# Layer norm variances as rows by four column tiles, spread by DMA, with eight PSUM banks in one pool

### What does this kernel compute?

```python
def _layer(x, wqkv, qs, ksc, wo, lg, lb, w1, b1, w2, b2):
    h = shift_token(x)
    qkv = h @ wqkv
    ...
    o = local_attention(q, k, v)
    x = x + o @ wo
    h = shift_token(x)
    mu = h.mean(-1, keepdims=True)
    var = h.var(-1, keepdims=True)
    h = (h - mu) / jnp.sqrt(var + 1e-05) * lg + lb
    h = h @ w1 + b1
    a, g = jnp.split(h, 2, axis=-1)
    h = a * jax.nn.gelu(g, approximate=False)
    x = x + h @ w2 + b2
    return x

x = L0_attn_input
xn = _layernorm(x, axis=-1)
x = x + _L0_attn_ref(xn, ...) + _L0_ffn_ref(xn, ...)
```

### Which lines change?

The variance matmul swaps its operands: 128x32 weights of 1/128 and the squares as data, for each token tile in a column tile of its own, so that tile t's variances lie as a row of 128 tokens, repeated on partitions 32t to 32t+31. The logarithm, exponential and Newton steps then run on 128x128 elements. Four DMAs on SyncE's queue read one row each and write it to all 128 partitions of `RSTDS`; the four matmuls of the spread are gone. The eight PSUM banks form one pool, from which doubles take an aligned pair and singles any bank. `PERIOD` and all of `TIMES` are new, so every engine's list of steps has another order.

```diff
-PERIOD = 16232
+PERIOD = 16490
...
-    "proj_a": (22115,),
-    "add_att": (22370,),
-    "wo": (15899, 24671),
-    "add_wo": (16221, 24895),
-    "centre": (16318, 25091),
-    "copy_h": (16557, 25661),
-    "var": (16780, 25783),
-    "guess_h": (17157, 25884),
-    "newton_h": (17234, 26062),
-    "spread": (17303, 26201),
-    "norm_h": (17500, 26402),
-    "up": (17693, 17699, 17854, 26646, 26712, 27157),
-    "gelu": (17839, 17903, 17932, 26844, 27039, 27509),
-    "hid": (17839, 18019, 18083, 26857, 27423, 27894),
-    "down": (18110, 29649),
-    "add_down": (18184, 30388),
-    "final": (31344,),
-    "final_add": (31893,),
-    "store": (46433,),
...
+    "proj_a": (29888,),
+    "add_att": (31061,),
+    "wo": (18066, 27065),
+    "add_wo": (18481, 27678),
+    "centre": (18596, 27698),
+    "copy_h": (18693, 27742),
+    "var": (18708, 28004),
+    "guess_h": (19102, 28440),
+    "newton_h": (19166, 28548),
+    "spread": (19188, 28927),
+    "norm_h": (19944, 29157),
+    "up": (20523, 20246, 20212, 29434, 29607, 29843),
+    "gelu": (20592, 20321, 20242, 29442, 29654, 30005),
+    "hid": (20852, 20602, 20451, 29677, 29842, 30378),
+    "down": (20940, 30846),
+    "add_down": (21211, 31185),
+    "final": (32328,),
+    "final_add": (32564,),
+    "store": (44476,),
 }
 
 
 ENGINE_STEPS = {
-    "sync": ("load",),
+    "sync": ("load", "spread"),
     "tensor": ("turn_x", "turn_rx", "q_a", "k_a", "v_a", "proj_qk", "proj_v", "turn_k", "turn_q", "scores", "turn_lo", "turn_hi",
...
-DOUBLE_BANKS, SINGLE_BANKS = ("double0", "double1"), ("single0", "single1", "single2", "single3")
-BANKS = DOUBLE_BANKS + SINGLE_BANKS
+BANKS = 8
 DOUBLES = ("scores", "proj_qk", "up")
...
-        count, fills, free_from = dict.fromkeys(BANKS, 0), dict.fromkeys(BANKS, 0), dict.fromkeys(BANKS, -1)
+        count, fills, free_from, last = [0] * BANKS, [0] * BANKS, [-10 ** 9] * BANKS, [None] * BANKS
         for key in self.steps["tensor"]:
             name, i, k = key
             if name == "values" and not opens_output(k) or name not in EMPTIED_BY and name != "values":
                 continue
-
-            bank = min(DOUBLE_BANKS if name in DOUBLES else SINGLE_BANKS, key=lambda n: free_from[n])
-            free_from[bank] = i * PERIOD + emptied_at(name, k)
-            count[bank] += 1
-            fills[bank] += name != "values"
-            self.turn[key] = (bank, count[bank], fills[bank])
+            n = self.pair_of_banks(free_from) if name in DOUBLES else self.one_bank(free_from, i * PERIOD + TIMES[name][k])
+            taken = range(n, n + (2 if name in DOUBLES else 1))
+            after = sorted({last[m] for m in taken} - {None})
+            count[n] += 1
+            fills[n] += name != "values"
+            self.turn[key] = (n, after, count[n], fills[n])
+            for m in taken:
+                free_from[m], last[m] = i * PERIOD + emptied_at(name, k), (n, count[n])
+
+    @staticmethod
+    def pair_of_banks(free_from):
+
+        return min(range(0, BANKS, 2), key=lambda n: max(free_from[n:n + 2]))
+
+    @staticmethod
+    def one_bank(free_from, now):
+
+        return min(range(BANKS), key=lambda n: (2 if free_from[n] > now else free_from[n ^ 1] <= now, free_from[n]))
...
-        MEAN = sb("MEAN", [P, 1])
+        MEAN = sb("MEAN", [P, SLOT])
...
-        HGUESS, HHALF, HRSTD = sb("HGUESS", [P, TILES]), sb("HHALF", [P, TILES]), sb("HRSTD", [P, TILES])
+        HGUESS, HRSTD = sb("HGUESS", [P, P]), sb("HRSTD", [P, P])
+        RSTDS = sb("RSTDS", [P, TILES, P])
...
-        bank = {name: ctx.enter_context(nc.psum_tensor("ps_" + name, [P, 1024 if "double" in name else 512], F32))
-                for name in BANKS}
-
-        filled = {n: sem("filled_" + n) for n in BANKS}
-        emptied = {n: sem("emptied_" + n) for n in BANKS}
+        two_banks = [ctx.enter_context(nc.psum_tensor(f"ps{n}", [P, 1024], F32)) for n in range(BANKS // 2)]
+
+        filled = [sem(f"filled{n}") for n in range(BANKS)]
+        emptied = [sem(f"emptied{n}") for n in range(BANKS)]
...
+        def bank(name, i, k=0):
+
+            n = plan.turn[name, i, k][0]
+            return two_banks[n // 2][:, 0:1024] if name in DOUBLES else two_banks[n // 2][:, n % 2 * 512:n % 2 * 512 + 512]
+
         def take(e, name, i, k=0):
 
-            n, count, _fills = plan.turn[name, i, k]
+            for n, count in plan.turn[name, i, k][1]:
+                e.wait_ge(emptied[n], count)
+            return bank(name, i, k)
+
+        def full(e, name, i, k=0):
+            n, _after, _count, fills = plan.turn[name, i, k]
+            e.wait_ge(filled[n], fills)
+            return bank(name, i, k)
+
+        def taken(e, name, i, k=0):
+
+            n, _after, count, _fills = plan.turn[name, i, k]
             e.wait_ge(emptied[n], count)
-            return bank[n]
-
-        def full(e, name, i, k=0):
-            n, _count, fills = plan.turn[name, i, k]
-            e.wait_ge(filled[n], fills)
-            return bank[n]
-
-        def taken(e, name, i, k=0):
-
-            n, count, _fills = plan.turn[name, i, k]
-            e.wait_ge(emptied[n], count + 1)
 
         def fills(name, i, k=0):
...
+                elif name == "spread":
+                    taken(sp, "var", i, k)
+                    sp.wait_ge(hidden_ready, plan.number["spread", i, k])
+                    for t in range(TILES):
+                        sp.dma_start(RSTDS[:, t, :], HRSTD[SLOT * t:SLOT * t + 1, None, :].to_broadcast([1, P, P])).then_inc(
+                            rstds_spread, 16)
...
                 elif name == "guess_h":
                     b = full(act, "var", i, k)
-                    act.activation(b[:, 4:8], b[:, 0:4], ACT.Ln, bias=EPS_C[:, 0:1]).then_inc(hvar_ln, 1)
+                    act.activation(b[:, P:2 * P], b[:, 0:P], ACT.Ln, bias=EPS_C[:, 0:1]).then_inc(hvar_ln, 1)
+                    old = plan.before("guess_h", i, k, 1)
+                    if old:
+                        taken(act, "var", *old)
                     act.wait_ge(hvar_ln, nth("guess_h", i, k))
-                    act.activation(b[:, 8:12], b[:, 4:8], ACT.Exp, scale=-0.5)
-                    act.activation(HGUESS[:, :], b[:, 4:8], ACT.Exp, scale=-0.5).then_inc(hrstd_guess, 1)
+                    act.activation(HGUESS[:, :], b[:, P:2 * P], ACT.Exp, scale=-0.5).then_inc(hrstd_guess, 1)
...
-                    dve.scalar_tensor_tensor(out=HHALF[:, :], in0=b[:, 8:12], scalar=-0.5, in1=HGUESS[:, :],
+                    dve.scalar_tensor_tensor(out=b[:, P:2 * P], in0=b[:, 0:P], scalar=EPS, in1=HGUESS[:, :],
+                                             op0=ALU.add, op1=ALU.mult).then_inc(hrstd_step, 1)
+                    dve.wait_ge(hrstd_step, n + 1)
+                    dve.scalar_tensor_tensor(out=b[:, 2 * P:3 * P], in0=b[:, P:2 * P], scalar=-0.5, in1=HGUESS[:, :],
                                              op0=ALU.mult, op1=ALU.mult).then_inc(hrstd_step, 1)
-                    dve.wait_ge(hrstd_step, n + 1)
-                    dve.scalar_tensor_tensor(out=b[:, 16:20], in0=b[:, 0:4], scalar=EPS, in1=HHALF[:, :],
-                                             op0=ALU.add, op1=ALU.mult).then_inc(hrstd_step, 1)
                     dve.wait_ge(hrstd_step, n + 2)
-                    dve.scalar_tensor_tensor(out=HRSTD[:, :], in0=b[:, 16:20], scalar=1.5, in1=HGUESS[:, :],
+                    dve.wait_ge(rstds_spread, 16 * TILES * plan.number["newton_h", i, k])
+                    dve.scalar_tensor_tensor(out=HRSTD[:, :], in0=b[:, 2 * P:3 * P], scalar=1.5, in1=HGUESS[:, :],
                                              op0=ALU.add, op1=ALU.mult).then_inc(empties("var", i, k), 1)
                 elif name == "norm_h":
-                    b = full(dve, "spread", i, k)
+                    dve.wait_ge(rstds_spread, 16 * TILES * nth("spread", i, k))
                     taken(dve, "centre", i, k)
-                    dve.tensor_tensor(HC_[:, :], b[:, :], HC_[:, :], ALU.mult).then_inc(empties("spread", i, k), 1)
+                    dve.tensor_tensor(HC_[:, :], RSTDS[:, :, :].rearrange("p t n -> p (t n)"), HC_[:, :], ALU.mult).then_inc(
+                        hidden_ready, 1)
...
-                        ins = pe.matmul(b[:, t:t + 1], HSQ[:, tokens(t)], MEAN[:, :], start=True, stop=True)
+                        ins = pe.matmul(b[SLOT * t:SLOT * t + SLOT, 0:P], MEAN[:, :], HSQ[:, tokens(t)], start=True, stop=True,
+                                        tile_position=(0, SLOT * t))
                     if (i, k) == (0, 0):
                         ins = fold_bias(b)
                     ins.then_inc(fills("var", i, k), 1)
-                elif name == "spread":
-                    taken(pe, "var", i, k)
-                    b = take(pe, "spread", i, k)
-                    for t in range(TILES):
-                        ins = pe.matmul(b[:, tokens(t)], HRSTD[:, t:t + 1].to_broadcast([P, P]), IDENT, start=True, stop=True)
```

(88 more changed lines are left out.)

### What does the profiler show before the change?

One profiled execution on the slowest core, in us unless ns is written; L12 is line 12 of the kernel. 1 busy time (PEld: TensorE's weight loads), 2 busy tenths in 40 slices (PEclk: granted clock), 3 DMA queues, 4 the chain that ended last, 5 costly groups with the idle time before them and its releaser, 6 DMA issues.

```text
span 1051.0 us, 29693 instructions
## 1 busy us (share of the span) xinstructions
PE 998.7 (95%) x10972; PEld 636.2 (61%) x10972; DVE 809.0 (77%) x1360; ACT 789.2 (75%) x2810; POOL 690.6 (66%) x683
## 2 busy tenths in 40 slices
PE   4999999999999999999999999999999999999986
PEld 2565566656666565765757556665666656576462
DVE  5776987868877788778887698786897778876842
ACT  3686768878688686976778786887868868697651
POOL 5765885569755797458955688556975579745650
PEclk9899999999999999999999999999999999999988
DMA  6000000000000000000000000000000000000000
GB/s 195 2 2 1 2 1 2 13 2 1 2 12 12 1 2 2 12 12 2 2 2 20 4 1 2 2 22 2 2 2 12 12 2 2 2 13 2 1 2 21
DMA packets 14936, 10.69 MB, mean 10 GB/s; under 512 B 3490, under 2 KB 14028, under 8 KB 14796
## 3 DMA queue, kind: packets, MB, share of 16 engines
q1 hardware_dynamic: 10572, 6.70, 2.2%
q10 hardware_dynamic: 4224, 2.10, 0.7%
HBM read 6.70 MB, written 2.10 MB: 8 GB/s over the span
## 4 chain that ended last, share of the span: by engine, by line
PE 65%; DVE 13%; ACT 10%; issue 7%; POOL 5%; POOLq 0%; DVEq 0%
PE ps_single L990 9%; PE ps_double L1067 8%; PE ps_double L917 8%; ACT PROB L591 7%; PE ps_double L963 7%; PE ps_single L1041 5%; PE ps_single L1074 4%; DVE NMAX L767 4%; DVE AN L745 3%; PE ps_single L930 3%; PE ps_double L953 3%; PE ps_single L1024 3%; PE ps_single L1014 2%; PE ps_single L923 2%; ACT SQ L553 2%
## 5 line engine op out<-in xcount | busy, mean ns | idle before, releaser
L591 ACT ACTIVATE PROB<-ps_double,NMAX 128x128 f32<-128x128 f32 (+1 forms) x1024 | 388.0, 417 | 55.9 <-DVE NMAX L767 50.2
L506 POOL TENSOR_TENSOR PROB<-PROB,RSUM 128x1024 f32<-128x1024 f32 x160 | 302.2, 1895 | 193.2 <-DVE RSUM L780 193.2
L591 ACT ACTIVATION_READ_ACCUMULATOR PROB<-ps_double,NMAX 128x1 f32 x1024 | 236.1, 231 | 0.0
L767 DVE TENSOR_REDUCE NMAX<-ps_double 128x8 f32<-128x1024 f32 (+1 forms) x160 | 195.0, 1218 | 49.1 <-PE ps_double L963 26.0
L990 PE MATMUL ps_single<-CONST,PROB 128*128 128x128 f32 x1280 | 186.3, 279 | 1.5 <-POOL PROB L506 1.2
L990 PEld LDWEIGHTS ps_single<-CONST,PROB 128*128 128x128 f32 x1280 | 144.7, 142 | 57.0 <-issue 45.2
L480 POOL TENSOR_TENSOR AN<-AN,T 128x1024 f32<-128x1024 f32 x64 | 151.4, 2365 | 24.3 <-DVE AN L745 24.3
L917 PE MATMUL ps_double<-WQKV,H 128*128 128x512 f32 x256 | 127.7, 622 | 13.5 <-DVE H L849 3.6
L499 POOL TENSOR_TENSOR AN<-AN,NN 128x1024 f32<-128x1024 f32 x64 | 121.7, 1902 | 5.3
L598 ACT ACTIVATE PT<-ps_single 128x512 f32<-128x512 f32 x160 | 97.4, 614 | 34.4 <-PE ps_single L990 34.3
L775 DVE COPY PT<-ps_single 128x512 f32<-128x512 f32 x160 | 107.8, 682 | 19.3 <-PE ps_single L990 17.3
(11 more groups left out here) (119 smaller groups left out, 1600.9 us busy)
## 6 DMA issues: line engine op xcount, KB each, us to landing
X<-in_L_attn_input SPq DMA_DIRECT2D x8, 256.0 KB, 2.8
out<-OUT ACTq DMA_DIRECT2D x8, 256.0 KB, 2.2
WQKV<-in_L_ffn_wqkv SPq DMA_DIRECT2D x2, 768.0 KB, 6.0
W<-in_L_ffn_w SPq DMA_DIRECT2D x2, 341.0 KB
KMA<-in_constants SPq DMA_DIRECT2D x1, 640.0 KB, 5.8
WO<-in_L_ffn_wo SPq DMA_DIRECT2D x2, 256.0 KB
CONST<-in_constants SPq DMA_DIRECT2D x1, 324.0 KB, 3.2
W<-in_L_ffn_w SPq DMA_DIRECT2D x4, 64.0 KB
```

The source lines that it names most:

```text
L506: pool.tensor_tensor(p, p, RSUM[:, r, 0:2 * heads, None].to_broadcast([P, 2 * heads, 1024 // (2 * heads)]), ALU.mult).then_inc(shares_read ...
L591: ins = act.activation(p, b[:, c], ACT.Exp, bias=NMAX[:, r % 4, one], accum_out=SUM[:, r % 4, one])
L767: dve.tensor_reduce(NMAX[:, double_slot(i, k) % 4, 0:2 * heads], b[:, :].rearrange("p (h k) -> p h k", h=2 * heads), AX_X, ALU.max, negate ...
```

### How fast was the old version?

| what | value |
|---|---|
| time, median of 3 | 1055.06 us (1053.43 to 1055.85) |
| the profiled execution | 1052.88 us, span 1051.0 us |
| TensorE busy (PE) | 998.7 us, 95% |
| VectorE busy (DVE) | 809.0 us, 77% |
| ScalarE busy (ACT) | 789.2 us, 75% |
| GpSimd busy (POOL) | 690.6 us, 66% |
| mean granted TensorE clock | 0.986 |
| chain that ended last | PE 65%, DVE 13%, ACT 10%, issue 7%, POOL 5% |

### Faster or slower?

The kernel now needs 11.4% more time.

The changed kernel takes 1174.78 us (median of 4 runs) against 1054.24 us before (median of 4). The ratio is 1.114, with a 95% interval of 1.112 to 1.116: it is 120.5 us slower, where a time of 1030 us, 24 us less than before, was forecast.

What follows compares the result with a forecast made beforehand. The prediction took TensorE to bound the kernel: 1055.1 us less 28.8 us of its work gives about 1026, plus 4 us allowed mainly for the DMA wait gives 1030 us, range 1010 to 1050.

Steps and rivals of the forecast that it cites:

- That TensorE bounds the kernel, and that 28.8 us of its work go: TensorE, 98% busy from 400 to 600 us: 18.2 + 15.3 us of matmuls removed, 4.7 added, 28.8 us less.
- nearly one for one: What leaves TensorE's stream shortens the time by almost as much, as long as the new order keeps its queue fed.
- The pool of eight banks had been expected to take idle time back: On TensorE, the bank pool may take back a part of the 2% idle time; no figure in us.
- That the DMA's trip is about 2.5 us: Before the normalising step: 256 KB stores land in 2.2 us, loads in 2.8; VectorE might stand for about 2.5 us.
- That the order puts other work in front of most of the trip, so that 4 us are enough: VectorE's queue, about 20% slack: other work precedes most of sixteen waits; 4 us allowed, with Newton steps and tail.
- The way to the other side, 1066 us: Uncovered DMA trip starves TensorE: 16 x 2.5 = 40 us against 28.8; chance of slower by over 0.2%: 0.14.
- The rival, that order and pool are to blame: Follow-up experiments' rival theory: the new order with the pool of banks costs the time, not the DMA's trip; no chance given.

### Why was the prediction wrong?

The main cause of the 120 us: the layer norm's reciprocal roots travel by DMA, the trip takes 9.1 us, and VectorE's in-order queue stands for 7.0 us of it on average in each of the 16 layer steps, with TensorE, ScalarE and GpSimd behind it. With the wait taken away, DMAs, order and banks as they were, the kernel took 1044.2 us in place of 1174.8. So the wait cost 130.6 us, where the forecast of 1030 us had allowed 4 us for it.

- **That TensorE bounds the kernel, and that 28.8 us of its work go.** Right in size: 26.7 us went (18.2 of the spread, and the variance matmuls fell from 15.3 to 6.8 us, where 4.7 were forecast). The step behind it, that this shortens the time nearly one for one, held only in part: without the wait for the DMA, TensorE was busy 24.6 us less than before (974.1 against 998.7), but the time fell by 9 us only, from 1053.3 to 1044.2, because TensorE's idle time grew from 52.3 to 68.0 us. The pool of eight banks had been expected to take idle time back; which of order, pool and rows added the 15.7 us is open.
- **That the DMA's trip is about 2.5 us.** This is the step that failed; with the next one it makes up the 4 us allowed for the wait, which measured 130.6. It took the landing times of loads and stores that touch all 128 partitions (2.8 and 2.2 us for 256 KB) for DMAs that read one partition 128 times. These land in 5.7 us for 64 KB, at 24 to 32 GB/s, and four of them go out one after another, so that the whole trip is 9.1 us. With the source alone changed to 128 partitions, they land in 1.9 us, the trip is 3.8 us and the kernel took 1067.9 us (one run): 106.9 of the 130.6 us. The Trainium skill, in "SBUF — State Buffer", section "Door 1: The DMA port swizzle", ties a DMA's rate to how many of 16 SBUF ports its partitions reach, with about 27 GB/s for one port; by that rule the rate of the trace, 28 GB/s in most slices, is that of one port, and the trace agrees in these slices, though not in a short rise to 121 GB/s in the middle; no run changed the port alone. An estimate from that figure of the Trainium skill, 64 KB at 27.2 GB/s, gives 2.4 us of moving data for one such DMA.
- **That the order puts other work in front of most of the trip, so that 4 us are enough.** Wrong too: there is some 2 us of it, and VectorE waited in 16 of 16 steps. Even the 3.8 us trip was not covered: it still cost 23.7 us (1067.9 - 1044.2). What VectorE's list holds between the roots and the normalising step follows from the new order in the diff, and the prediction did not count it. With layer 1's normalising step placed later, seven of that layer's eight waits fell to about 1.2 us, but the bank plan changed with the order and the kernel took 1243.6 us.
- **What was not in the sum: the clock.** After each of the 16 standstills TensorE came back at a granted 0.50 (1.2 GHz). The MLP's first product, which runs then, took 121.6 us, and 91.3 without the wait: 30.2 of the 130.6 us. The Trainium skill, in "TensorE: Matmul & The Clock Gate", section "What's actually happening", says that the array's clock has two rates and that idling brings the lower one; in this trace it fell from 1.00 to 0.50 within the 6.3 us in which TensorE did nothing.
- **The way to the other side, 1066 us.** The mechanism was named rightly (VectorE stands, TensorE starves, a full pass-through), and sized at 16 x 2.5 = 40 us. It measured 100.6 us of idle time, 6.3 us a step, plus 30.2 us of low clock. That the kernel with the faster DMAs came out at 1067.9 us, near this 1066, is luck: there the wait cost 23.7 us and not 40, the idle time elsewhere had grown by 15.7 us, and 24.6 us of busy time were gone and not 28.8.
- **The rival, that order and pool are to blame.** Not in the changed kernel, which without the wait is 0.8% faster than the one before (interval 0.6% to 1.0%). But they are no free parts either: the old order with the pool, the rows and the spread by matmuls took 1118.4 us, 66 us more than before, and with the DMA spread 1269.4 us. The new order with the spread put back to matmuls took 1164.5 us, with new waits for banks, as its plan has none to spare for the spread. So the DMA's wait is the cause in this kernel, but taking out the DMA alone does not win the time back. How the 66 us divide between pool and rows is open.

### What carries over to other kernels?

Time a DMA by a DMA of the same shape: bytes alone do not set it, and a broadcast out of one SBUF partition was the slow shape here (5.7 us against 1.9 for the same 64 KB). Before a wait goes into an in-order queue, add up the work that stands in that queue between the issue and the wait; what is missing is paid by every engine behind it, and was paid here on TensorE once more through the clock (30.2 us). Where a plan of buffers is worked out from the order, a step moved or added changes two things, so look for new buffer waits before reading its time.

### What did the runs show of the hardware?

- Four DMAs of 64 KB that each read one SBUF partition 128 times moved data at 24 to 32 GB/s in most slices and landed in a median of 5.7 us (4.5 to 7.3). Those that read 128 partitions, with as many bytes to the same places, landed in 1.9 us (1.8 to 3.1).
- In the step shown TensorE stood for 6.3 us and the granted clock fell to 0.50 in that time; it read 0.50 for the next 3 us of full work and a mean of 0.79 over the 5 us after. It read 0.50 on resuming in all 16 steps. Over the kernel the mean granted clock was 0.945, and 0.993 without the wait.
- With the DMA traffic, 4.2 MB more written inside SBUF, but without the wait for it the kernel took 1044.2 us, 9 us less than the kernel before. No run leaves the traffic alone out, so what it costs by itself is not measured.
- The variance sums cost TensorE 6.8 us as 64 matmuls of 128x32 weights and 128 columns in four column tiles, and 15.3 us as 64 matmuls of 128x128 weights and one column.
